# A two-layer adaLN transformer: its prologue reordered, and work of the first head pair moved from VectorE to ScalarE and GpSimd

**Profiler page.** How to read it: one execution, slowest core, us unless ns; L and a number is a source line. 1 busy time by engine, 2 the same in 40 slices (tenths; PEclk the granted TensorE clock), 3 DMA queues, 4 the chain that set the end, 5 groups by cost and what they waited for, 6 DMA issues and landing times.

```text
span 527.8 us, 6430 instructions; the slowest of 8 cores (523.0 to 527.8 us)
## 1 busy us (share of the span) xinstructions
PE 460.1 (87%) x2101; PEld 266.8 (51%) x2101; DVE 373.3 (71%) x785; ACT 249.9 (47%) x441; POOL 199.5 (38%) x301
## 2 busy tenths in 40 slices
PE   1699999999999999999994999888899837666997
PEld 1465443444545555454443566656466516543465
DVE  3559899999998898882318899895119835758701
ACT  1212266666689896667662233323436700431463
POOL 4620023446556777777551000022400143468000
PEclk9999899999999999999997899979999987695999
DMA  7936150303030303005000000000000041057001
GB/s 181 284 52 100 30 165 1 63 0 63 1 61 2 61 1 71 13 1 195 25 1 0 2 0 0 2 0 1 0 0 2 0 128 31 1 117 172 7 2 41
DMA packets 15727, 24.74 MB, mean 47 GB/s; under 512 B 7663, under 2 KB 11742, under 8 KB 15438
## 3 DMA queue, kind: packets, MB, share of 16 engines
q1 hardware_dynamic: 14558, 22.46, 18.0%
q0 software_dynamic: 1136, 1.87, 1.5%
HBM read 12.53 MB, written 1.57 MB: 27 GB/s over the span
## 4 chain that ended last, share of the span: by engine, by line
PE 68%; DVE 19%; DMA 4%; issue 4%; ACT 2%; SPq 1%; POOL 1%; DVEq 0%; POOLq 0%
PE psA L620 26%; PE psO L620 21%; PE psB L620 16%; DVE q_t L430 2%; DVE masked_sink L1149 2%; DVE max_clear L1152 2%; DMA wmod<-in_wmod 1%; DVE maxes_e L1518 1%; DMA q_e<-split_e_qL 1%; DMA yT<-u_scratch 1%; DVE mid L1347 1%; DVE sp_l L1451 1%; SPq L617 1%; PE psA L1779 1%; PE psA L1676 1%
## 5 line engine op out<-in xcount | busy, mean ns | idle before, releaser
L620 PE MATMUL psA<-k_slot,q_slot 96*128 96x512 f32 x256 | 108.3, 447 | 1.8 <-DVE max_all L1149 0.9
L946 ACT ACTIVATE probs<-psB 128x512 f32<-128x512 f32 x161 | 91.3, 600 | 35.8 <-PE psB L620 35.3
L1149 DVE CUSTOM_DVE_ANT_0 masked_sink<-psA,mask_qk,max_clear 128x512 bf16<-128x512 f32 x128 | 90.7, 742 | 0.2
L1152 DVE TENSOR_REDUCE max_clear<-psA 128x1 f32<-128x512 f32 x128 | 84.3, 683 | 9.0 <-PE psA L620 8.5
L620 PEld LDWEIGHTS psA<-k_slot,q_slot 96*128 96x128 f32 x256 | 47.8, 191 | 61.2 <-DVE max_all L1149 39.2
L620 PE MATMUL psO<-probs,v_mem 128*17 128x512 f32 x512 | 67.4, 598 | 0.9 <-POOL probs L809 0.9
L620 PE MATMUL psB<-q_slot,k_slot 97*128 97x512 f32 x161 | 64.2, 405 | 0.0
L946 ACT ACTIVATE probs<-psO 128x512 f32<-128x512 f32 x79 | 47.4, 600 | 17.8 <-PE psO L620 17.5
L808 POOL TENSOR_SCALAR probs<-probs 128x256 f32<-128x256 f32 x64 | 25.6, 400 | 79.0 <-ACT probs L946 78.8
L809 POOL TENSOR_TENSOR probs<-probs,keep_kq 128x256 f32<-128x256 f32 x64 | 47.1, 736 | 5.3
L434 POOL TENSOR_SCALAR veps<-mv 128x2 f32<-128x2 f32 (+1 forms) x18 | 5.4, 302 | 109.2 <-DVE mv L1078 109.0
(11 more groups left out here) (294 smaller groups left out, 801.9 us busy)
## 6 DMA issues: line engine op xcount, KB each, us to landing
w_late<-in_w_late SPq DMA_DIRECT2D x1, 2816.0 KB, 12.8
k_slot<-split_kH SPq DMA_DIRECT2D x32, 64.0 KB, 2.5
q_slot<-split_qH SPq DMA_DIRECT2D x32, 64.0 KB, 2.5
wmod<-in_wmod SPq DMA_DIRECT2D x1, 1536.0 KB, 17.6
x<-in_x SPq DMA_DIRECT2D x4, 256.0 KB, 6.3
wmod<-in_wmod SPq DMA_DIRECT2D x1, 1024.0 KB, 14.6
k_slot<-split_kL SPq DMA_DIRECT2D x16, 64.0 KB, 2.5
q_slot<-split_qL SPq DMA_DIRECT2D x16, 64.0 KB, 2.6
```

The lines of the kernel that those rows point to most:

```text
L620: return nc.tensor.matmul(o, l, r, start=first, stop=last, **kw)
L946: exp_done.on(act.activation(probs[group % 2][:, j, :], pair_bank(u)[1], ACT.Exp))
L1149: ins = dve.tensor_tensor_reduce(masked_sink[r % 2][:], item_bank(k), mask_qk[:, HALF - P - c:2 * HALF - P - c], 1.0, clear, ALU.add, ALU. ...
L1152: ins = dve.reduce_max(clear, item_bank(k), AX.X)
```

**Timings so far.**

- time, median of 3 runs: 529.26 us (528.57 to 544.97)
- the profiled execution: 529.62 us, span of the shown core 527.8 us
- spans of the 8 cores: 523.0 to 527.8 us
- PE busy: 460.1 us (87%)
- DVE busy: 373.3 us (71%)
- ACT busy: 249.9 us (47%)
- POOL busy: 199.5 us (38%)

**Task.**

```python
# x: (4, 1024, 256). Two layers; in each, with m = silu(c) @ wmod cut in six:
ga = (2 * (ga >= 0) - 1) * jnp.maximum(jnp.abs(ga), 0.25)
gb = (2 * (gb >= 0) - 1) * jnp.maximum(jnp.abs(gb), 0.25)
h = _layernorm(x, axis=-1) * (1 + ca) + sa
x = x + ga * attention(h)
h = _layernorm(x, axis=-1) * (1 + cb) + sb
x = x + gb * ffn(h)
# attention of layer 0: 16 heads of 16, Tlen = 1024, CHUNK = 64
q = (x @ Wq.T + bq).reshape(Bsz, Tlen, H, D).transpose(0, 2, 1, 3)
k = (x @ Wk.T + bk).reshape(Bsz, Tlen, H, D).transpose(0, 2, 1, 3)
v = (x @ Wv.T + bv).reshape(Bsz, Tlen, H, D).transpose(0, 2, 1, 3)
scores = jnp.einsum('bhqd,bhkd->bhqk', q, k) * attn_scale[0]
mask = (idx[None, :] > idx[:, None]) & same_block
w = jax.nn.softmax(jnp.where(mask[None, None], -jnp.inf, scores), axis=-1)
out = jnp.einsum('bhqk,bhkd->bhqd', w, v)
out = out.transpose(0, 2, 1, 3).reshape(Bsz, Tlen, C) @ Wo.T + bo
# ffn of layer 0: gate, up and down in blockwise FP4; layer 1: linear attention on
# softplus features, then attention over experts of nested widths (8 heads of 32)
```

**Modification.** The second half of the tokens is measured right after the first is normalised, the modulation columns are taken after it, and one projection goes ahead of the turning of the second half. The value bias is no longer added to the value products (ScalarE now copies them out), but to the attention's output, feature by feature, as it is copied to `hT` (each row of weights sums to one). The last value product goes behind the first 4 items. For projections 4 to 7 ScalarE writes the whole value beside the high part, and GpSimd subtracts. Pair 0's low parts are stacked by DMAs of GpSimd's queue, on a signal of their own. The clamp of the gains and `1 + cb` (11 steps in place of 9) run on GpSimd, two steps at most behind each mask of pair 0. The lead grows from 6 to 14 over pairs 0 and 1. One scaling of `qe` goes behind the attention.

```diff
-        lead = self.START + (self.LEAD - self.START) * (step + 1) // self.STEPS if pair == 0 else self.LEAD
+        lead = min(self.LEAD, self.START + (self.LEAD - self.START) * (pair * self.STEPS + step + 1) // (2 * self.STEPS))
...
-        FIRST_ITEMS = (4, 7, 10, 13, 16, 20, 24, 28, 32)
+        FIRST_ITEMS = (4, 7, 11, 14, 17, 20, 24, 28)
...
+        def pair_parts(queue, p, side, level):
+            f, at = divmod(p, PF)
+            src, slot = (2 * at + side) * HD0, p % s0.SLOTS
+            landed = first_low_in[side] if p == 0 and level == "L" else pair_in[p][side]
+            for name, parts, stack in (("k", s0.K_PARTS, k_slot[slot]), ("q", s0.Q_PARTS, q_slot[slot])):
+                for i in (i for i, part in enumerate(parts) if part == level):
+                    landed.on(queue.dma_start(stack[i * HD0:(i + 1) * HD0, side, :].bitcast(F32),
+                                                  (HL0, HL1)[f][name + level][src:src + HD0, :].bitcast(F32)))
+        def pair_landed(engine, p, side):
+            engine.wait_ge(pair_in[p][side].sem, pair_in[p][side].at(PAIR_DMAS if p else PAIR_DMAS - FIRST_LOWS))
+            if p == 0:
+                engine.wait_ge(first_low_in[side].sem, first_low_in[side].at(FIRST_LOWS))
...
+                        if p % PF == 0 and side == 0:
+                            sp.wait_ge(high.sem, high.at((4, 8)[p // PF]))
+                        pair_parts(sp, p, side, "H")
+                        if p == 0:
+                            continue
+                        if p == 1 and side == 0:
+                            sp.wait_ge(low.sem, low.at(4))
+                        if p == PF and side == 0:
+                            sp.wait_ge(late_low.sem, late_low.at(4))
+                        pair_parts(sp, p, side, "L")
...
+                    load(in_v_col, v_col[:, f:f + 1], a["rows"][ROWS.index("v0"), f * P:(f + 1) * P].unsqueeze(1))
...
                 pad(0)
-                for h in range(2):
-                    rstd_of(LN_FIRST[h], halves[h])
+                pad(1)
+                rstd_of(LN_FIRST[0], halves[0])
                 own(pool.memset(mask_qk[:], 0.0))
                 for dst, src in ((mask_qk[:, HALF - P:HALF], "mask_qk"), (keep_kq[:], "mask_kq")):
                     in_masks.on(pool.dma_start(dst, a[src]))
+                rstd_of(LN_FIRST[1], halves[1])
                 done(const_set, pool.memset(ones[:], 1.0))
-                for slot in range(1, s0.SLOTS):
-                    pad(slot)
+                pad(2)
                 done(v_ones, pool.memset(v_aug[:, :, :, HD0:HD0 + 1], 1.0))
+                pool.wait_ge(low.sem, low.at(4))
+                for side in range(2):
+                    pair_parts(pool, 0, side, "L")
+                for n in range(4, 2 * 4):
+                    name, f, half = PROJECTIONS[n]
+                    pool.wait_ge(late_whole.sem, late_whole.at(n - 3))
+                    whole = HL1[name + "L"][:, half_cols(half)]
+                    done(late_low, pool.tensor_tensor(whole, whole.bitcast(F32), HL1[name + "H"][:, half_cols(half)].bitcast(F32), ALU.subtract))
...
+                CLAMP_PARTS = 11
+                size = w_a[:, EARLY.index("v0")]
+                def clamp_gains(i):
+                    if i == 0:
+                        pool.wait_ge(modrow_taken.sem, modrow_taken.at(4))
+                        own(pool.tensor_scalar(modrow[:, :, CB, :], modrow[:, :, CB, :], 1.0, 1.0, ALU.add, ALU.mult))
+                        return
+                    gain, part = divmod(i - 1, 5)
+                    g = modrow[:, :, (GA, GB)[gain], :]
+                    if part == 0:
+                        own(pool.tensor_scalar(sign[:], g, 0.0, 2.0, ALU.is_ge, ALU.mult))
+                    elif part == 1:
+                        own(pool.tensor_scalar(sign[:], sign[:], -1.0, 1.0, ALU.add, ALU.mult))
+                    elif part == 2:
+                        own(pool.tensor_tensor(size, g, sign[:], ALU.mult))
+                    elif part == 3:
+                        own(pool.tensor_scalar(size, size, 0.25, 1.0, ALU.max, ALU.mult))
+                    else:
+                        ins = pool.tensor_tensor(g, size, sign[:], ALU.mult)
+                        if i < CLAMP_PARTS - 1:
+                            own(ins)
+                        else:
+                            done(mod_done, ins)
                 for p in range(s0.PAIRS):
                     for kt in range(NT):
                         mask_probs(p, kt)
+                        if p == 0:
+                            for i in range(2 * kt, min(2 * kt + 2, CLAMP_PARTS)):
+                                clamp_gains(i)
...
+                def first_in(half):
                     for f in range(NF):
                         act.wait_ge(turned.sem, turned.at(T_FIRST + half * NF + f + 1))
                         hT_ready.on(act.activation(hT[:, f, half_cols(half)], first_bank(half, f), ACT.Identity,
                                                    scale=modcol[:, 0, 1, f:f + 1], bias=modcol[:, 0, 0, f:f + 1]))
+                def split_high(n):
+                    name, f, half = PROJECTIONS[n]
+                    act.wait_ge(proj_ps.sem, proj_ps.at(n + 1))
+                    bias = COL[name + "0"][:, f:f + 1]
+                    high.on(act.activation((HL0, HL1)[f][name + "H"][:, half_cols(half)], pair_proj_bank(name, f, half), ACT.Identity, bias=bias))
+                    if f:
+                        late_whole.on(act.activation(HL1[name + "L"][:, half_cols(half)].bitcast(F32), pair_proj_bank(name, f, half), ACT.Identity, bias=bias))
+                def first_values(u):
+                    act.wait_ge(vproj_ps.sem, vproj_ps.at(u + 1))
+                    v_ready.on(act.activation(v_aug[:, 2 * u:2 * u + 2, :, 0:HD0], psB[u % 2][:].rearrange("p (t h d) -> p t h d", t=2, h=H0), ACT.Identity))
+                first_in(0)
                 act.wait_ge(q_scaled.sem, q_scaled.at(1))
-                for n, (name, f, half) in enumerate(PROJECTIONS):
-                    act.wait_ge(proj_ps.sem, proj_ps.at(n + 1))
-                    high.on(act.activation((HL0, HL1)[f][name + "H"][:, half_cols(half)], pair_proj_bank(name, f, half), ACT.Identity,
-                                           bias=COL[name + "0"][:, f:f + 1]))
+                split_high(0)
+                first_in(1)
+                for n in range(1, 4):
+                    split_high(n)
+                for u in range(NT // 2):
+                    first_values(u)
+                for n in range(4, 2 * 4):
+                    split_high(n)
+                act.activation(table_sink[:], ident[:, 0:1], ACT.Exp)
...
-                    attn_ready.on(act.activation(hT[:, 1, half_cols(half)], back_bank(half), ACT.Identity))
+                    act.wait_ge(in_v_col.sem, in_v_col.at(NF))
+                    attn_ready.on(act.activation(hT[:, 1, half_cols(half)], back_bank(half), ACT.Identity, bias=v_col[:, 1:2]))
...
+                def first_stats(half):
                     for i in (2 * half, 2 * half + 1):
                         dve.wait_ge(in_x[i].sem, in_x[i].at(1))
-                    normalise(LN_FIRST[half], x, xn, tiles_of(half), True)
-                    if half == 0:
-                        dve.wait_ge(modcol_ps.sem, modcol_ps.at(1))
-                        mc = psA[0][:, 0:2 * NF].rearrange("p (i r) -> p i r", i=2)
-                        own(dve.tensor_copy(modcol[:, 0, 0], mc[:, 0, :]))
-                        modcol_taken.on(dve.tensor_scalar(modcol[:, 0, 1], mc[:, 1, :], 1.0, None, ALU.add))
+                    for t in tiles_of(half):
+                        ins = dve.bn_stats(stats[:, t, :], x[:, t, :])
+                    own(ins)
+                    aggregate(LN_FIRST[half], tiles_of(half))
+                def first_norm(half):
+                    dve.wait_ge(rstd_ready.sem, rstd_ready.at(LN_FIRST[half] + 1))
+                    for t in tiles_of(half):
+                        ins = dve.tensor_scalar(xn[:, t, :], x[:, t, :], rstd[:, t:t + 1], mrs[:, t:t + 1], ALU.mult, ALU.subtract)
+                    xn_ready.on(ins)
+                first_stats(0)
+                first_norm(0)
+                first_stats(1)
+                dve.wait_ge(modcol_ps.sem, modcol_ps.at(1))
+                mc = psA[0][:, 0:2 * NF].rearrange("p (i r) -> p i r", i=2)
+                own(dve.tensor_copy(modcol[:, 0, 0], mc[:, 0, :]))
+                modcol_taken.on(dve.tensor_scalar(modcol[:, 0, 1], mc[:, 1, :], 1.0, None, ALU.add))
+                dve.wait_ge(in_first.sem, in_first.at(4))
                 dve.wait_ge(in_proj.sem, in_proj.at(2))
                 own(dve.tensor_scalar(W["q0"], W["q0"], scale_sb[:, 0:1], None, ALU.mult))
                 q_scaled.on(dve.tensor_scalar(COL["q0"], COL["q0"], scale_sb[:, 0:1], None, ALU.mult))
                 dve.wait_ge(q_scaled.sem, q_scaled.at(1))
```

(89 more changed lines are left out.)

**Predicted.** The prediction took TensorE to bound the attention behind pair 0, and TensorE and VectorE to limit each other before it. Gains of 4 + 0.5 + 3 = 7.5 us took 529.3 to 521.8 us; predicted 522, range 517.5 to 527.

**Effect.** Change in run time: +1.1%.

The changed kernel takes 535.15 us in its profiled execution against 529.62 before. The ratio to the kernel before is 1.0107, 95% interval 1.0064 to 1.015. Medians over all executions are higher (540.26 us), because some executions ran at a lower clock on half of the chip; ratios leave those out.

What follows compares the result with a forecast made beforehand.

Steps and rivals of the forecast that it cites:

- four row maxima only move from pair 0 to pair 1: Head pairs 0 and 1: the lead over two pairs takes four maxima, about 2.6 us, from pair 0 into pair 1.
- 3 us from a lighter VectorE: Pair 0: with 4.3 us of clamps and four maxima off VectorE, TensorE regains its lost rate, capped at about 3 us.
- feared loss of 8 us by late masks: Pair 0, strongest opposing case: GpSimd late with masks and low parts, TensorE waits some 8 us, kernel about 530 us.
- the first maxima 4 us sooner: Prologue: one projection runs during the second half's normalisation, one value product moves behind the first maxima; they come about 4 us sooner.
- the low parts as the risk: Prologue: the 4 us gain was conditional on the low parts having landed by GpSimd's queue.
- 0.5 us gained: First maxima to pair 0's first score: four late splits leave VectorE, one value product returns to TensorE; 0.5 us net.
- a gain would have been kept: Behind pair 0: TensorE is busy 9.92 of 10 us, so the earlier gain is kept.
- The value bias on the features: Attention output: adding the value bias to the features replaces a copy at the same cost.

**Why the prediction was wrong.**

The forecast was 522 us, 7.5 us faster; the kernel became 1.1% slower (ratio 1.0107, interval 1.0064 to 1.015).

Of the 7.5 us, 4.5 were to come ahead of the first mask, where the average core lost 1.1, and 3 in head pairs 0 to 2, where it lost 1.4. The pairs' times are those between GpSimd's first masks.

**The main cause of the slowdown is the lead over two pairs.** The forecast said that four row maxima only move from pair 0 to pair 1, at no cost there. That step failed. The forecast read TensorE's full rate behind pair 0 only as a sign that a gain is kept there, and not as a price for four more products. From the first mask of pair 0 to that of pair 3 passed, on the mean of the cores:

| us | clamp on VectorE | clamp on GpSimd |
|---|---|---|
| lead grown within pair 0 | 81.7 (also the kernel before) | 80.0 |
| lead grown over pairs 0 and 1 | 82.6 | 83.1 (the changed kernel) |

In the kernel before with only the slow lead added, this stretch grew from 81.7 to 82.8 us and the kernel became slower by 0.36% (interval 0.18 to 0.53%). In the changed kernel with only the lead put back, the ratio to the kernel before was 0.9946 (0.9882 to 1.001) in place of 1.0107. With the slow lead alone, pair 0 became 1.2 us shorter (TensorE waited 0.6 us at its end for the row of pair 1's maxima, which came later in the stream), pair 1 0.9 longer and pair 2 1.0 longer (1.3 on the mean, with the falls of the clock told below).

Pair 1 is longer by TensorE's own time. In the kernel before, both engines were full there. Windows of core 2 of the kernel before; columns: stretch, length, busy us (count) of PE, PEld, DVE, ACT, POOL, granted clock, DMA share, GB/s.

```profile
98.00:124.00 26.00, 26.00 (x137) 12.91 (x135) 25.86 (x63) 17.77 (x35) 13.46 (x22) 1.00 0.18 31
```

With the slow lead TensorE starts 36 row-maximum products in pair 1 in place of 32, and no wait of it over 0.25 us shows there. Its products start 0.24 us apart, so four more are worth about 1 us (an estimate from these two rows of the changed kernel, core 2, timeline):

```profile
127.42 0.40 PE L640 MATMUL psA<-k_slot,q_slot 96*128 96x512 f32 x1
127.66 0.40 PE L640 MATMUL psB<-q_slot,k_slot 97*128 97x512 f32 x1
```

Pair 2 is longer by a stall. About 6 us after its first mask VectorE takes a reduction, a scaling and a reciprocal for the FFN's weights between two row maxima, and TensorE waits for VectorE's `max_clear`: 0.4 us before, 1.2 us with the slow lead. VectorE comes to this place later against GpSimd. Timeline of core 2, first of the kernel before, then of the changed one:

```profile
128.60 0.34 DVE L1202 TENSOR_SCALAR w_max_up<-w_max_up 128x96 f32<-128x96 f32 x1
128.83 0.84 POOL L779 TENSOR_TENSOR nat_gate<-nat_gate,w_inv_gate 128x384 f32<-128x384 f32 x1
```

```profile
130.46 0.84 POOL L809 TENSOR_TENSOR nat_gate<-nat_gate,w_inv_gate 128x384 f32<-128x384 f32 x1
130.58 0.79 DVE L1263 TENSOR_SCALAR w_max_up<-w_max_up 128x96 f32<-128x96 f32 x1
...
132.75 0.50 PE L640 MATMUL psA<-k_slot,q_slot 96*128 96x512 f32 x1 [1.18 <-DVE max_clear L1234]
```

The scaling took 0.34 us where it started 0.23 us ahead of GpSimd's multiplication, and 0.79 where it started behind it, ending 0.07 us after it. That is so on every core of every profiled kernel with the slow lead (40 cores, 0.77 to 0.81 us) and on none of those with the lead within pair 0 (24 cores). It makes 0.45 of the 0.8 us by which the stall grew; that the rest is VectorE's backlog was not tested apart.

Windows of the changed kernel on core 3, with the stall in the second; columns as above.

```profile
125.00:130.00 5.00, 5.00 (x26) 2.61 (x22) 4.93 (x12) 3.45 (x8) 2.94 (x5) 1.00 0.54 96
130.00:135.00 5.00, 3.82 (x16) 1.57 (x16) 4.11 (x9) 1.31 (x3) 1.12 (x2) 0.66 0.00 0
```

On three of the eight cores the granted clock fell behind the stall: 0.66 is a stretch partly at 1.2 GHz and partly at 2.4. These cores need 28.2 us for pair 2, the others 26.9. Over all profiled kernels the clock fell at this place on 11 of the 40 cores with the 1.2 us stall and on none of the 24 with 0.4. Where such a fall meets the slowest core, it counts in full.

**Pair 0, step "3 us from a lighter VectorE": right in direction, half in size, and undone by the lead.** With the old lead, GpSimd's clamp shortens pair 0 from 30.1 to 28.6 us and the stretch from 81.7 to 80.0: 1.7 us. In the changed kernel pair 0 is 1.0 us shorter and the stretch 1.4 longer. It is not 3, because eleven clamp steps cost GpSimd 14.7 us (four of them 1.93 us each) where nine had cost VectorE 4.3, and TensorE then waits for GpSimd's masks, 1.8 us with the old lead. The feared loss of 8 us by late masks did not come: with the slow lead, the clamp on either engine gave pair 0 within 0.2 us of the same length.

**Prologue, step "the first maxima 4 us sooner": failed.** The time from the silu to the first row-maximum product is 26.4 us, 26.5 before. Two things took the gain. VectorE's normalisation of the second half took 4.7 to 4.9 us on all cores but 2.0 before, since two of GpSimd's memsets now lie beside it; with them held back it took 1.4 us, and the product came 1.5 us sooner. The Trainium skill, page "SBUF — State Buffer", section "SBUF: two separate sides", says that VectorE's two-port modes and GpSimd share one pair of ports, which the one that starts first holds for its whole instruction. The trace agrees: on core 2 the four steps ran from 20.2 to 24.9 us and ended behind the two memsets, which ran from 20.4 to 24.1. And TensorE then idled 2.1 to 2.4 us for the last high part of the stack, where before it had not waited, with a value product in that place. The forecast had named the low parts as the risk; with the low parts in the same queue as the high ones the wait was 1.3 to 1.6 us. The Trainium skill, page "DMA: Bandwidth & Descriptors", section "Queues, rings and completion order", has each transfer engine take turns between the queues it has work for; the high part that lands 4.3 to 4.6 us after its issue instead of 2.4 to 2.5 fits it. On balance the second queue neither paid nor cost much: with one queue the product came 0.2 us sooner, less than the spread between cores.

**From the first maximum to the first score, step "0.5 us gained": failed.** It takes 29.4 us to the first mask where no clock falls, 28.9 before: the value product that moved into this stretch and the work taken off VectorE come to 0.5 us lost, net. The rest is the granted clock: one fall on the way makes it 31.1, two 32.7. The eight cores had 6 falls before and 7 after, and 13 with the memsets held back, where that took 1.2 of the 1.5 us gained. Windows of core 2 of the changed kernel show the idle time for the stacks and then the fall:

```profile
35.00:40.00 5.00, 2.59 (x12) 1.95 (x11) 0.60 (x1) 0.92 (x2) 0.36 (x1) 1.00 0.92 115
40.00:45.00 5.00, 5.00 (x14) 3.62 (x14) 3.62 (x9) 0.61 (x1) 0.00 (x0) 0.66 0.60 108
```

Such a gap does not stand ahead of every fall: the six of the kernel before came at 50 to 53 us, with no idle stretch of TensorE over 0.25 us between 30 and 60.

**What held.** Pairs 3 to 6 keep their pace, 100.4 us before and after, so a gain would have been kept, and the loss was. The value bias on the features cost nothing that the trace shows.

**What stays open.** The average span grew by 2.9 us and the time of the profiled execution by 5.5. Core 5, the slowest, had its silu at 13.7 us (11.2 on average), two clock falls before the first mask and one in pair 2; the falls and the arrival of the loads differ from core to core and run to run. The step of the ratio from 1.0107 to 0.9946 with the lead put back is some 8 us, more than the 3.1 us that its attention saves. The two were measured at different times, each against its own runs of the kernel before, and the changed kernel was not run again beside the second. A kernel that was, the changed one with only the memsets held back, has nearly the same attention (83.3 us) and a ratio of 1.0044 (0.9972 to 1.0117), so part of the 8 us may be the baselines; the part behind the attention also varied between 273 and 285 us from core to core and run to run. Which share of the 8 us is the lead's is not settled; that it makes the kernel slower is, and its 3.1 us in the attention (2.6 on cores without a fall) are the largest loss that was found. With clamp and lead both put back the prologue alone still left the first mask 1.3 us late on average, at a ratio of 1.0037 (0.998 to 1.0094), which does not tell it from no change.

**What to carry to other kernels.**

Where two engines are both nearly full, moving queued work from one stage to the next is free only if the next stage has slack in every engine that the work passes: read the busy windows of the stage that receives the work, not only of the one that is relieved. A row maximum needs a product of TensorE and a reduction of VectorE, and in pair 1 both were full. A change that should start an engine earlier has to be checked for what now runs beside it (a memset on the neighbour, a transfer on a second queue) and for the idle gaps it opens on TensorE, which here were at times followed by a fall of the clock. And a step that is cheap on one engine is to be priced by its own row on the other before it is moved.

**What the runs showed of the hardware.**

- GpSimd's `tensor_scalar` on 128x512 f32 took 0.62 us with an addition followed by a multiplication and 1.93 us with a comparison or a maximum followed by a multiply; minimum and maximum together on 128x256 took 0.40 us. VectorE did an addition, a comparison or a maximum on 128x512 in 0.42 us.
- VectorE's normalising steps from SBUF to SBUF, four of 128x256, took 1.38 us alone and 4.70 to 4.87 us beside two GpSimd memsets of 1.8 us. In the kernel before, a scaling of two columns of `col_sb` that started together with such a memset, at 21.63 us, took 1.82 us, the length of the memset. A scaling of 128x96 took 0.34 us when it started ahead of a GpSimd multiplication of 0.84 us, and 0.77 to 0.81 us when it started 0.1 us behind it.
- In the changed kernel an idle stretch of TensorE of 1.2 us was followed by a fall of the granted clock on three of eight cores, one of 2.1 to 2.4 us, before the first row maxima, on three. In the kernel before, six cores had a fall with no such stretch ahead of it. A fall cost 1.3 to 1.7 us.
- With pair 0's low parts on GpSimd's queue, two issues of SyncE took 2.19 us instead of 1.22, and a part landed 4.3 to 4.6 us after its issue instead of 2.4 to 2.5.
